# A decoder layer whose engine loops over head pairs, batches and MLP groups are written out

**Profile.** The page is one execution under the profiler, slowest core; times in us unless marked ns, Lnnn a source line. Parts: engine busy times, 40 slices in busy tenths (PEclk is TensorE's granted clock), DMA queues, the critical chain, the costliest instruction groups (busy, mean ns, idle before and its releaser), DMA issues.

```text
span 1211.8 us, 22908 instructions
## 1 busy us (share of the span) xinstructions
PE 1139.1 (94%) x7572; PEld 1010.6 (83%) x7572; DVE 932.9 (77%) x2170; ACT 622.6 (51%) x1573; POOL 321.8 (27%) x257
## 2 busy tenths in 40 slices
PE   4999998999989999999978999998799999999996
PEld 4899998999989999999855887887477777777775
DVE  5999996999979999999988788788656455454554
ACT  4566664666656666665645565455444223232232
POOL 3243332334323343332251333322134100000000
PEclk9999998999999999999987999999899999999998
DMA  9100000100000010000001000000122000000000
GB/s 359 43 28 11 19 18 4 28 10 24 14 12 19 10 27 10 1 2 2 1 22 53 1 0 0 0 0 1 35 78 64 1 1 18 1 0 17 1 9 27
DMA packets 16352, 29.37 MB, mean 24 GB/s; under 512 B 2681, under 2 KB 7801, under 8 KB 15961
## 3 DMA queue, kind: packets, MB, share of 16 engines
q1 hardware_dynamic: 15524, 27.60, 6.9%
q10 hardware_dynamic: 720, 0.42, 0.1%
HBM read 25.91 MB, written 2.10 MB: 23 GB/s over the span
## 4 chain that ended last, share of the span: by engine, by line
PE 74%; DVE 12%; issue 9%; POOL 3%; ACT 1%; DMA 1%; SPq 0%; DVEq 0%; ACTq 0%; POOLq 0%
PE bank L1331 14%; PE bank L1333 14%; PE bank L1332 14%; PE bank L1655 9%; PE bank L1407 4%; PE bank L1359 4%; PE bank L1396 3%; PE bank L1517 3%; DVE rq L1064 2%; POOL qkr L611 2%; PE bank L1408 2%; PE bank L1358 2%; PE bank L1642 2%; PE bank L1494 2%; DVE xsum L1098 1%
## 5 line engine op out<-in xcount | busy, mean ns | idle before, releaser
L611 POOL TENSOR_TENSOR qkr<-rcos,rsin 128x512 f32<-128x512 f32 x128 | 165.2, 1290 | 295.7 <-DVE rsin L971 295.7
L737 ACT ACTIVATE qkb<-bank,bqk 128x256 f32<-128x256 f32 x256 | 107.6, 472 | 187.5 <-PE bank L1333 185.7
L1331 PE MATMUL bank<-xh,wqkh 128*128 128x256 f32 x512 | 169.5, 331 | 12.6 <-POOL wqkl L583 12.6
L1333 PE MATMUL bank<-xl,wqkh 128*128 128x256 f32 x512 | 145.8, 285 | 3.3 <-issue 3.3
L1332 PE MATMUL bank<-xh,wqkl 128*128 128x256 f32 x512 | 145.2, 284 | 0.0
L931 ACT ACTIVATE hh_<-hf 128x512 fp32r<-128x512 f32 (+1 forms) x68 | 43.0, 632 | 162.4 <-DVE hf L1259 154.1
L1255 DVE TENSOR_TENSOR gu_t<-bank,act_g 128x512 f32<-128x512 f32 (+1 forms) x68 | 47.0, 691 | 95.3 <-PE bank L1333 74.8
L1331 PEld LDWEIGHTS bank<-xh,wqkh 128*128 128x128 f32 x512 | 98.5, 192 | 15.9 <-issue 9.3
L1331 PE MATMUL bank<-xh,guh 128*128 128x512 f32 (+1 forms) x272 | 108.8, 400 | 0.0
L1333 PE MATMUL bank<-xl,guh 128*128 128x512 f32 (+1 forms) x272 | 108.0, 397 | 0.0
L1332 PE MATMUL bank<-xh,gul 128*128 128x512 f32 (+1 forms) x272 | 107.9, 397 | 0.0
(11 more groups left out here) (222 smaller groups left out, 3373.0 us busy)
## 6 DMA issues: line engine op xcount, KB each, us to landing
guraw<-in_wgu SPq DMA_DIRECT2D x17, 256.0 KB, 2.6
qkraw<-in_wqk SPq DMA_DIRECT2D x16, 256.0 KB, 2.7
xraw<-in_xT SPq DMA_DIRECT2D x4, 512.0 KB, 7.8
vraw<-in_wv SPq DMA_DIRECT2D x8, 256.0 KB, 2.9
oraw<-in_wo SPq DMA_DIRECT2D x8, 256.0 KB, 3.8
y<-in_x SPq DMA_DIRECT2D x1, 2048.0 KB, 13.2
wox<-in_wox SPq DMA_DIRECT2D x1, 2048.0 KB, 19.5
dnraw<-in_wdn SPq DMA_DIRECT2D x16, 128.0 KB, 2.6
```

The source lines that it names most:

```text
L611: pool.tensor_tensor(qkr[:, k % 2, :, :], rcos[:, k % 2, :, :], rsin[:, k % 2, :, :], ALU.add).then_inc(rope_done, 1)
L737: ins = act.activation(qkb[:, k % 2, j, :], bQK[k % 2][:, j * T:(j + 1) * T], ACT.Identity, bias=bqk[:, bass.ds(col, 1)])
L1331: pe.matmul(dst, lh, rh, start=first, stop=False)
L1333: return pe.matmul(dst, lh, rl, start=False, stop=last)
```

**Old kernel.**

| what | value |
|---|---|
| median of 3 runs | 1218.6 us (1217.86 to 1218.67) |
| the profiled execution's own time | 1213.59 us |
| span of its profile | 1211.8 us |
| instructions in the profile | 22908 |
| PE busy | 1139.1 us (94%) |
| DVE busy | 932.9 us (77%) |
| ACT busy | 622.6 us (51%) |
| POOL busy | 321.8 us (27%) |
| mean granted TensorE clock | 0.975 of full speed |

**Reference program.**

```python
x = _layernorm(x + _L0_attn_ref(x, W_Q, b_Q, W_K, b_K, W_V, b_V, W_O, b_O))
x = _layernorm(x + _L0_xattn_ref(x, ctx_2048, itok, W_kvc, W_dq, W_uq, W_qr, W_uk, W_kr, W_uv, W_o))
x = _layernorm(x + _L0_ffn_ref(x, router_w, w_gate, w_up, w_down, sw_gate, sw_up, sw_down, shared_gate_w))
# self-attention, per batch and head
Q, K = _apply_rope(Q, cos, sin), _apply_rope(K, cos, sin)
z = softmax(where(causal, Q @ K.T / sqrt(128), -inf)) @ V
out = einsum('bqnd,ndm->bqm', z, W_O) + b_O
# MLP: every expert on every token, weighted by the top-2 router weights
h = silu(x @ w_gate[e]) * (x @ w_up[e]); routed += (h @ w_down[e]) * combine[:, e]
```

**Change tried.** All loops on the engines are replaced by Python loops, so every trip is its own code, and `base`, `pair`, `b` and `g` are integers in every step. All semaphore targets and all offsets into tiles and weights are then constants. The tests on `isinstance(base, int)` in the steps now also see pair 0 and group 0 as integers; no wait that the first trips need is dropped by them, and pair 0 gains waits on `xl_ready`. Tiles, operations and their order on each engine stay.

```diff
             for s in range(-QK, 0):
                 step(0, 0, 0, s, 0, UNITS)
-            with eng.Fori(0, PAIRS // 2 - 1) as two:
-                for par in range(2):
-                    for s in range(UNITS):
-                        step(two * (2 * UNITS) + par * UNITS, two * 2 + par, par, s, 0, 2 * UNITS)
-            for s in range(UNITS):
-                step((PAIRS - 2) * UNITS, PAIRS - 2, 0, s, 0, 2 * UNITS)
-            for s in range(UNITS):
-                step((PAIRS - 1) * UNITS, PAIRS - 1, 1, s, 0, UNITS)
+            for pair in range(PAIRS):
+                for s in range(UNITS):
+                    step(pair * UNITS, pair, pair % 2, s, 0, 2 * UNITS if pair < PAIRS - 1 else UNITS)
...
             prologue()
-            with eng.Fori(0, B - 1) as b:
-                body(b, True)
-            body(B - 1, False)
+            for b in range(B):
+                body(b, b < B - 1)
...
                 step(0, 0, s, 0, CH)
-            for s in range(CH):
-                step(0, 0, s, 0, 2 * CH)
-            end(0)
-            with eng.Fori(1, GROUPS - 1) as g:
+            for g in range(GROUPS):
                 for s in range(CH):
-                    step(g * CH, g, s, 0, 2 * CH)
+                    step(g * CH, g, s, 0, 2 * CH if g < GROUPS - 1 else CH)
                 end(g)
-            for s in range(CH):
-                step((GROUPS - 1) * CH, GROUPS - 1, s, 0, CH)
-            end(GROUPS - 1)
...
-            with sp.Fori(0, PAIRS - 1) as pair:
-
+            for pair in range(PAIRS - 1):
```

**Estimate beforehand.** The prediction took PE to bound self-attention, with no hole in its matmuls between the joints. From 1218.6 us it took 15.2 for two jumps and 0.8 for cross attention, giving 1202.6, called 1203 us, range 1199 to 1210.

**Outcome.** The kernel now needs 1.5% less time.

| | before | after |
|---|---|---|
| median | 1218.2 us (4 runs, 1212.2 to 1218.7) | 1198.2 us (4 runs, 1196.8 to 1200.6) |
| profiled execution's own time | 1213.59 us | 1197.04 us |
| span of its profile | 1211.8 us | 1195.2 us |
| granted TensorE clock, mean | 0.975 | 0.980 |
| busy PE, DVE, ACT, POOL | 1139.1, 932.9, 622.6, 321.8 us | 1132.2, 933.5, 622.9, 321.7 us |

The ratio of after to before is 0.9849, with a 95% interval of 0.9813 to 0.9885: faster by 1.5%. Executed instructions fell from 22908 to 21456, with the same 7572 matmuls and the same work on the other engines.

A forecast was written before the change was run, and what follows sets the result against it.

The forecast's parts named there:

- A jump costs 7.6 us: Self-attention loop: 32 rotary sums take 142.11 us within the first trip, 149.69 us across a jump back, so 7.6 us each.
- All on the path that sets the end: Self-attention loop: its two jumps back, 15.2 us, were all claimed to lie on the path that sets the kernel's end.
- The first trip is itself code that runs for the first time and has no hole, so written-out pairs keep its pace: Self-attention: written-out pairs were expected to keep the first trip's pace, 32 rotary sums in 142.11 us.
- the rival in which each long stretch of straight code stalls anew: Self-attention: a 7.6 us stall in each of eight pairs, not two, adds 45.6 us, giving 1264 us; slower had chance 0.03.
- The MLP gives nothing: MLP loop: no gain, since groups 1 and 2 take 80.31 us each, with the jump back and without one.
- Cross attention may give 0.8 us: Cross attention: constant addresses may give 0 to 0.2 us a batch, about 0.8 us in all.
- Waits on constants alone give nothing where PE has no hole: Waits whose targets become constants: claimed to gain nothing by themselves wherever PE has no hole.
- 1218.6 - 15.2 - 0.8: Whole kernel: starting time less two self-attention jumps (15.2 us) and cross attention (0.8 us), giving 1202.6 us.

**Why the prediction was right, and where a term was off.**

The prediction was 1202.6 us as a sum, called 1203, in a range of 1199 to 1210, with 0.93 for faster; the kernel took 1198.2 us (1196.8 to 1200.6) against 1218.2 before. The direction and the mechanism held; the sum was 4.4 us too high, and the median lies just under the range.

The main cause of the gain is the jump back of the self-attention loop, taken twice. A joint is the place where one trip of a loop ends and the next begins; its cost is what the work, paced by the rotary sums on GpSimd, takes longer across it than in the written-out kernel. In the two profiled executions the two joints cost 13.0 us, of 16.6 us by which the spans differ. With this loop alone put back into the written-out kernel, on all engines but SyncE, the median was 1213.5 us, and the two joints cost 12.0 us in its profile; with a hint ahead of the jump that it will be taken, and with the jumps still taken, they cost 0.7 us; with registers in the waits of four of the eight pairs but no jump taken, nothing. PE's branch itself shows it: taken back in the attention loop it took 4.08 and 4.12 us, not taken 0.08 us, taken with the hint 0.44 and 0.49 us, and taken in the short loops of cross attention and the MLP 0.2 us. So it is neither the registers nor the compare, and what the hint takes away is what is dear. The reading that fits all of these is that the code at the jump's target has to be brought in again, while the same code written out runs on without a hole.

The Trainium skill states this rule: in "Runtime: NRT & Kernel Launch", section "Instruction fetch mechanics", fetching ahead is purely sequential, TensorE holds 2048 instructions and the other engines 512, and a taken branch to a place outside what is held forces a fetch before execution goes on. This case agrees on either side of TensorE's figure: a trip of the attention loop has 1120 matmuls and as many weight loads on PE, 2240 without its waits and register work, and shows the hole; a group of the MLP has 425 and 425, 850 in all, and shows none. For the other engines the runs do not bracket the figure.

Step by step:

- "A jump costs 7.6 us", read from the pace of the rotary sums across the first joint. The first joint did cost 7.25 us, but the second only 5.76, and the prediction doubled the first. Two joints were 13.0 us, not 15.2. The granted clock differs the same way: 0.83 in the 20 us behind the first joint, 0.91 behind the second, with holes of much the same size (3.77 and 3.71 us on PE). The prediction named the lower clock as a part of the cost and did not price it joint by joint.
- "All on the path that sets the end" held. The last rotary sum of self-attention came 12.7 us earlier, and the end 16.6 us.
- "The first trip is itself code that runs for the first time and has no hole, so written-out pairs keep its pace" held: 141.8 and 142.3 us for the first and the second 32 units of work. This was the argument against the rival in which each long stretch of straight code stalls anew and the kernel goes to 1264 us.
- "The MLP gives nothing" held: 80.31 us a group before and after. "Cross attention may give 0.8 us" held: a batch went from 24.2 to 24.0 us, and from the first batch's output projection to the last one of all (686.04 to 851.79 us before, 672.73 to 837.73 after) it came to 0.75 us.
- "Waits on constants alone give nothing where PE has no hole" held: with four of the eight pairs on registers, no jump taken, PE did 160 matmuls in 20 us, against 159.
- The mis-sized step is the sum, "1218.6 - 15.2 - 0.8". It took savings that were read from one profiled execution off a median of others. That execution took 1213.6 us, 5.0 us less than the median from which they were subtracted, and its clock was 0.975. In 44 runs of the kernel before that stood beside the experiments, those with a mean clock of 0.980 or 0.981 took 1204.7 to 1205.7 us, and those at 0.962 to 0.966 took 1214.9 to 1219.2. The written-out kernel ran at 0.976 to 0.980 and took 1196.8 to 1200.6 us. In the medians the difference is 20.0 us.
- In the two profiled executions the difference is 16.6 us, close to the 16.0 of the forecast, and that closeness is in part luck: the joints were 2.2 us too dear in the sum, and about 3 us came from stretches for which it had no term, 0.6 us in the first layer norm and the way into cross attention, 1.6 us in the second and the way into the MLP (both at a higher clock than before, 0.90 against 0.88 and 0.86 against 0.82) and 0.9 us at the very end.

How much of the 20 us goes with the clock can be estimated from these numbers. At 0.980 and 0.981 the kernel before took 1204.7 to 1205.7 us and at 0.980 the written-out one 1196.8 and 1197.0, which is about 8 to 9 us. PE's holes in which nothing is waited for (2.10, 1.67, 2.04 and 1.67 us, 7.5 in all) and the 0.8 us of cross attention add up to about that. The other 11 to 12 us would then go with the lower clock of the usual execution of the kernel before. Not all of that need be the loop's doing. In the profiled pair a lower clock is shown behind both joints, but also in both stretches with the layer norms. And kernels without a dear jump have such executions too: with registers but no jump taken, one of four took 1204.4 us at 0.968; with only the short loops back, four of ten took 1205.6 to 1210.1 us at 0.966 to 0.969. None of the written-out kernel's four did. So some of the 20 us can be the luck of which executions were drawn; how much stays open.

The prediction read only PE's hole, but the cost is not PE's alone. With the loop on PE alone the joints cost 3.4 and 3.9 us; with it on VectorE, ScalarE and GpSimd alone 4.2 and 4.1 us, because VectorE stood still for 2.77 us and PE then waited 2.30 us for it. On all four they overlap to 6.4 and 5.6 us.

**What to carry to other kernels.**

Look at the joint between two trips before writing a loop out: if the saturated engine, or one that it waits for, stands there for nothing that the profile shows, writing the loop out, or hinting the jump ahead, takes most of it away (here the hint left 0.7 us at the joints and brought a new stall of 1.1 us elsewhere); if the pace of the work is the same across the joint (as for the MLP's groups), there is nothing to gain. The trace's record of the branch says it too: on PE a jump back took 4.1 us where it was dear and 0.2 us where it was not. Price each joint by the pace across it and not by its hole, and each one for itself, since the clock behind it differs from joint to joint. Take savings from a profiled execution off that execution's time, and look at the clocks of the others before you carry them over to the median.

**What the runs showed of the hardware that was not expected.**

- The branch back of the attention loop held PE's sequencer for 4.08 and 4.12 us, and matmuls already on their way hid about half of it: the hole behind it was 2.0 to 2.1 us. VectorE's branch took 0.07 us, and its hole of 2.59 us began 0.4 us later.
- One jump back opened two holes on PE, not one: 2.10 us, then about 1.5 us of work, then 1.67 us. Both are PE's own: with the loop on PE alone they were 1.42 and 1.39 us, again with 1.5 us of work between. That a second block of code had to be brought in would explain it; it was not tried.
- PE's first hole was longer in the kernels with more engines in loops, in one trace of each: with PE alone in a loop 1.42 us at the first joint and 1.65 us at the second, with four engines 1.74 and 1.77 us, and 2.10 and 2.04 us in the kernel before, where SyncE has a loop too.
- Executions of the kernel before took 1204.7 to 1219.2 us, and their time followed the mean granted clock (0.981 down to 0.962).
- The clock behind a joint fell with more engines in loops, in one trace of each kernel: with the loop on PE alone the granted clock was 1.00 over the 20 us behind each joint, with it on the other three 0.91 and 0.91, and on all four 0.83 and 0.91. Where the clock fell, a part of what a jump costs was thus paid as slower matmuls after the engines ran again.
